# A cross-network kernel's beginning: weight sums off TensorE, weight product ahead of the contractions

### Which function is being tuned?

```python
X = X0
for gw, gb, cw, cb in layers:                      # cw1: 64x39x39, cw2 and cw3: 64x39x64
    H = jnp.einsum('bhd,de->bhe', X0, gw) + gb
    Xn = jnp.einsum('bhd,bmd,ohm->bod', H, X, cw) + cb[None, :, None]
    pools.append(Xn.sum(axis=-1))
    X = Xn
y = jnp.concatenate(pools, axis=-1) @ fcW.T + fcb
```

### Which lines change?

`cw3` comes in another layout, on 128 partitions, half of the fields on each 64. GpSimd multiplies it with `fc3` in one instruction, and VectorE sums it in two. The five chunks of `vt` go to five places in four free PSUM banks, ahead of the first contraction, which no longer has anything between its parts. The first step's order changes: the second spread comes before the weight product, H of step 1 is begun after the first contraction, and GpSimd fills step 1's biases and splits its X0 after unit 1's product, not before the first. `c1` is loaded after X0.

```diff
+        vt_banks, q_bank, y_bank = (*pairs[2], hbank, acc, pairs[2][0]), pairs[2][1], pairs[0][0]
 ...
+            sp.dma_start(fc3_sb[:, :], fc3_in[:, :]).then_inc(fc3_loaded, 16)
             sp.dma_start(sel_raw[:, 0:SELS[0]], sel_in[:, 0:SELS[0]]).then_inc(sel_in_1, 16)
-            sp.dma_start(cw3_vt[:, :], cw3[:, :]).then_inc(cw3_in, 16)
+            sp.dma_start(cw3_sb[:, :, :].rearrange("p h o -> p (h o)"), cw3[:, :]).then_inc(cw3_in, 16)
+            load_x0(0)
             sp.dma_start(c1[0:K, :, :].rearrange("p i o -> p (i o)"), c1_in[:, :]).then_inc(c1_loaded, 16)
-            load_x0(0)
 ...
-            def make_w3():
-                pe.wait_ge(cw3_in, 16)
-                pe.wait_ge(cols_in, 16)
-                for h in range(F):
-                    last = nc.tensor.matmul(w3_bank[0:O, h:h + 1], cw3_vt[:, h * O:(h + 1) * O], fc3, start=True, stop=True)
-                last.then_inc(w3_made, 1)
-
-            def make_vt(c):
-                if c == 0:
-                    pe.wait_ge(cw2_in, 16)
-                wait(pe, vt_copied, c - 1)
-                cut = slice(c * N, min((c + 1) * N, F * O))
-                nc.tensor.matmul(vt_banks[c % 2][0:H3, 0:cut.stop - cut.start], w3t[:, :], cw2_sb[:, cut], start=True, stop=True).then_inc(vt_made, 1)
+            def make_vt():
+                pe.wait_ge(w3_made, 1)
+                pe.wait_ge(cw2_in, 16)
+                for c, bank in enumerate(vt_banks):
+                    if c == CHUNKS - 1:
+                        pe.wait_ge(vt_copied, 1)
+                    cut = slice(c * N, min((c + 1) * N, F * O))
+                    nc.tensor.matmul(bank[0:H3, 0:cut.stop - cut.start], w3t[:, :], cw2_sb[:, cut], start=True, stop=True).then_inc(vt_made, 1)
 ...
             def run_first(step):                       # TensorE
                 n, buf = step.n, step.buf
-                spread_v(buf, 1)
+                contract(step, 0)
+                pe.wait_ge(vt_copied, CHUNKS)
                 pe.wait_ge(const_steps, 3)
+                spread_v(buf, 2)
                 quarter(0, 1, 1)
-                contract(step, 0, make_vt)
-                make_vt(CHUNKS - 1)
                 contract(step, 1)
-                pe.wait_ge(vt_copied, CHUNKS)
-                spread_v(buf, 2)
-                quarter(1, 1, 1)
                 spread_extra(buf, 0)
                 pe.wait_ge(sel_done, 2)
                 spread_v(buf, 3)
+                quarter(1, 1, 1)
                 contract(step, 2)
 ...
-            make_w3()
             pe.wait_ge(sel_done, 1)
             pe.wait_ge(h_rest, QUARTERS)
             spread_v(0, 0)
-            pe.wait_ge(w3_copied, 1)
+            spread_v(0, 1)
+            make_vt()
+            pe.wait_ge(vt_copied, 2)
+            pe.wait_ge(cols_in, 16)
             make_q()
             pe.wait_ge(c1_loaded, 16)
+            pe.wait_ge(vt_copied, 4)
             steps_of(pe, run)
 ...
+            constants()
             for q in range(QUARTERS):                  # VectorE
                 rests(q, pairs[1 + q // 2][q % 2], 0, 0)
+            dve.wait_ge(cols_in, 16)
+            nc.vector.tensor_copy(w3t[:, F:H3], fc2)
+            dve.wait_ge(w3_multiplied, 1)
+            for half in range(2):
+                count = HALF3 - half
+                last = nc.vector.tensor_reduce(w3t[:, half * HALF3:half * HALF3 + count], w3_terms[half * O:(half + 1) * O, 0:count, :], AX_X, ALU.add)
+            last.then_inc(w3_made, 1)
 ...
                 for t in range(UNITS):                 # GpSimd
+                    if step.first and t == 2:
+                        fill(1)
+                        rest_x0(pool, nc.gpsimd, 1, 1)
 ...
-            for buf in range(2):
-                fill(buf)
-            rest_x0(pool, nc.gpsimd, 1, 1)
+            fill(0)
+            pool.wait_ge(fc3_loaded, 16)
+            pool.wait_ge(cw3_in, 16)
+            nc.gpsimd.tensor_tensor(out=w3_terms, in0=cw3_sb[:, :, :], in1=fc3_sb[:, :].unsqueeze(1).to_broadcast([2 * O, HALF3, O]),
+                                    op=ALU.mult).then_inc(w3_multiplied, 1)
```

More of the change, by code:

```diff
@@ L41 @@
 CHUNKS = -(-F * O // N)
+HALF3 = H3 // 2
 EVICTS = 2
@@ L71, in wait, with cin_kernel @@
         eng.wait_ge(sem, value)
-def cin_kernel(nc, x0t, x0h, x0e, gw, gb, c1_in, cw2, cw3, cols, rows, sel_in, h2_dram, vt_dram, out):
+def cin_kernel(nc, x0t, x0h, x0e, gw, gb, c1_in, cw2, cw3, cols, rows, fc3_in, sel_in, h2_dram, vt_dram, out):
     with ExitStack() as ctx:
@@ L94, in cin_kernel @@
         cs = (c1, c2)
-        cw3_vt = sb("cw3_vt", [O, F * O])
+        cw3_sb = sb("cw3_sb", [2 * O, HALF3, O])
+        fc3_sb = sb("fc3_sb", [2 * O, O])
+        vt_sb = sb("vt_sb", [H3, F * O])
         cw2_sb = sb("cw2_sb", [O, F * O])
@@ L106, in cin_kernel @@
         prod = sb("prod", [KB[0], BUFS, 2, TILES, N])
-        prodx = sb("prodx", [max(KX), 2, 2, N])
+        prodx = sb("prodx", [128, 2, 2, N])
         x1_sb = sb("x1_sb", [128, N])
@@ L125, in cin_kernel @@
         acc, hbank = ps[:, 6, :], ps[:, 7, :]
-        w3_bank, q_bank, vt_banks, y_bank = acc, hbank, pairs[2], pairs[0][0]
+        vt_banks, q_bank, y_bank = (*pairs[2], hbank, acc, pairs[2][0]), pairs[2][1], pairs[0][0]
+        w3_terms = prodx[:, :, :, :].rearrange("p l s n -> p (l s n)")[:, 0:HALF3 * O].rearrange("p (h o) -> p h o", o=O)
         cb1, fc1, one_sides = cols_sb[:, 0:1], cols_sb[:, 1:2], cols_sb[:, 2:4]
-        fc3, fc2, cb2 = cols_sb[0:O, 4:5], cols_sb[0:O, 5:6], cols_sb[0:O, 6:7]
+        fc2, cb2 = cols_sb[0:O, 5:6], cols_sb[0:O, 6:7]
         vsel, xsel, at = [[], []], [], 0
@@ L148, in cin_kernel @@
         cw3_in = sem("cw3_in")
+        fc3_loaded = sem("fc3_loaded")
         cw2_in = sem("cw2_in")
@@ L168, in cin_kernel @@
         h_rest = sem("h_rest")
+        w3_multiplied = sem("w3_multiplied")
         w3_made = sem("w3_made")
-        w3_copied = sem("w3_copied")
         vt_made = sem("vt_made")
@@ L286, in _ @@
             sp.wait_ge(vt_copied, CHUNKS)
-            sp.dma_start(vt_dram[:, :], cw3_vt[0:H3, :]).then_inc(vt_stored, 16)
+            sp.dma_start(vt_dram[:, :], vt_sb[:, :]).then_inc(vt_stored, 16)
             sp.wait_ge(vt_stored, 16)
@@ L330, in spread_extra, with contract @@
                                      start=True, stop=True).then_inc(extra_spread, 1)
-            def contract(step, t, between=None):
+            def contract(step, t):
                 layer, j = unit(t)
@@ L343, in contract @@
                                                 start=(j == 0 and i == 0), stop=False)
-                    if between is not None:
-                        between(i)
                 if j == VGROUPS - 1:
@@ L488, in run_first @@
                 n, buf = step.n, step.buf
-                copy_for_pool(step, 1)
+                copy_for_pool(step, 2)
                 act.wait_ge(filled, 4)
                 heads(0, hbank, 1, 1)
[L492 to L496, removed]
+                copy_for_pool(step, 3)
                 heads(1, hbank, 1, 1)
-                copy_for_pool(step, 3)
                 evict_x1(step)
@@ L545, in _ @@
             copy_for_pool(Step(0, 0), 0)
+            copy_for_pool(Step(0, 0), 1)
+            for c, bank in enumerate(vt_banks):
+                act.wait_ge(vt_made, c + 1)
+                cut = slice(c * N, min((c + 1) * N, F * O))
+                nc.scalar.copy(vt_sb[:, cut], bank[0:H3, 0:cut.stop - cut.start]).then_inc(vt_copied, 1)
             act.wait_ge(x0t_1_in, 32)
@@ L614, in constants, with copy_q @@
                                         ALU.mult, ALU.add)
+            def copy_q():
                 dve.wait_ge(q_made, 1)
@@ L623, in run_first @@
                 multiply(step, 1)
-                rests(0, hbank, 1, 1)
+                copy_q()
                 dve.wait_ge(sel_in_2, 16)
@@ L627, in run_first @@
                 multiply(step, 2)
+                rests(0, hbank, 1, 1)
+                multiply_extra(step, 0)
                 rests(1, hbank, 1, 1)
-                multiply_extra(step, 0)
                 multiply(step, 3)
@@ L760 @@
         cols[half, 0], cols[half, 1], cols[half, 2 + side] = p["L0_rec_cb1"], fc[0, :O], 1.0
-    cols[:O, 4], cols[:O, 5], cols[:O, 6] = fc[0, 2 * O:], fc[0, O:2 * O], p["L0_rec_cb2"]
+    cols[:O, 5], cols[:O, 6] = fc[0, O:2 * O], p["L0_rec_cb2"]
+    cw3 = np.zeros((2, O, HALF3, O), np.float32)
+    for half in range(2):
+        count = HALF3 - half
+        cw3[half, :, :count] = p["L0_rec_cw3"][:, half * HALF3:half * HALF3 + count].transpose(2, 1, 0)
+    fc3 = np.repeat(fc[:, 2 * O:], 2 * O, 0)
     rows = np.concatenate([fc[0, 2 * O:], fc[0, O:2 * O], p["L0_rec_cb3"], p["L0_rec_cb2"], p["L0_rec_fcb"]])
@@ L766 @@
         "x0t": x0t, "x0h": x0h, "x0e": x0e, "gw": gw, "gb": gb, "c1": c1,
-        "cw2": p["L0_rec_cw2"].reshape(O, -1), "cw3": p["L0_rec_cw3"].reshape(O, -1),
-        "cols": cols, "rows": rows, "sel": np.stack(sel, 1),
```

(2 more changed lines are left out.)

### Where does the old version spend its time?

How to read it: one execution, slowest core, us unless ns; L and a number is a source line. 1 busy time by engine, 2 the same in 40 slices (tenths; PEclk the granted TensorE clock), 3 DMA queues, 4 the chain that set the end, 5 groups by cost and what they waited for, 6 DMA issues and landing times.

```text
span 992.9 us, 13680 instructions
## 1 busy us (share of the span) xinstructions
PE 961.5 (97%) x4448; PEld 397.3 (40%) x4448; DVE 792.7 (80%) x912; ACT 286.9 (29%) x681; POOL 795.2 (80%) x236
## 2 busy tenths in 40 slices
PE   5778999999999999999999999999999999999997
PEld 4123444444444444444444443444444344444432
DVE  4355888888888888888889888888988888898884
ACT  2221333232232323223232322323332232333211
POOL 2338889888888888888888888888888888888884
PEclk9998999999999999999999999999999999999999
DMA  7433544554554455455445445544554554454340
GB/s 194 141 134 124 207 169 167 219 194 166 193 203 170 168 219 193 159 202 201 167 173 219 190 161 202 200 166 175 219 189 159 205 198 161 182 219 184 147 197 1
DMA packets 27105, 177.14 MB, mean 178 GB/s; under 512 B 3981, under 2 KB 4855, under 8 KB 19148
## 3 DMA queue, kind: packets, MB, share of 16 engines
q1 hardware_dynamic: 27092, 176.97, 48.7%
HBM read 171.45 MB, written 5.51 MB: 178 GB/s over the span
## 4 chain that ended last, share of the span: by engine, by line
PE 92%; issue 4%; POOL 2%; POOLq 1%; ACT 0%; DMA 0%; DVE 0%; SPq 0%
PE ps L342 67%; PE ps L324 10%; PE ps L350 5%; PE ps L311 5%; PE ps L329 4%; POOL prod L702 1%; PE ps L366 1%; POOLq L75 1%; POOL hsplit L688 0%; DMA x0t_sb<-x0t_dram 0%; ACT hpool L470 0%; POOL x0split L205 0%; SPq L271 0%; POOL gbsplit L708 0%; ACT x0split L463 0%
## 5 line engine op out<-in xcount | busy, mean ns | idle before, releaser
L342 PE MATMUL ps<-prod,c 117*64 117x512 f32 (+1 forms) x3072 | 699.2, 603 | 11.1 <-POOL prod L702 11.1
L702 POOL TENSOR_TENSOR prod<-hpool,x0rep 117x1536 f32<-117x1536 f32 (+1 forms) x96 | 381.2, 3989 | 114.8 <-ACT hpool L470 114.8
L702 POOL TENSOR_TENSOR prod<-hpool,h2rep 126x1536 f32<-126x1536 f32 (+2 forms) x96 | 366.5, 3834 | 39.9 <-ACT hpool L470 39.9
L342 PEld LDWEIGHTS ps<-prod,c 117*64 117x64 f32 (+1 forms) x3072 | 216.8, 138 | 395.3 <-issue 374.5
L578 DVE TENSOR_TENSOR prod<-ps,x0rep 117x2048 f32<-117x2048 f32 x96 | 219.3, 2285 | 37.9 <-PE ps L324 36.7
L578 DVE TENSOR_TENSOR prod<-ps,h2rep 117x2048 f32<-117x2048 f32 (+1 forms) x96 | 219.3, 2284 | 26.5 <-PE ps L324 26.5
L470 ACT COPY hpool<-ps 117x512 f32<-117x512 f32 x192 | 106.4, 588 | 455.1 <-PE ps L324 454.4
L324 PE MATMUL ps<-hsplit,sel 104*117 104x512 f32 (+1 forms) x384 | 120.2, 422 | 0.0
L559 DVE TENSOR_TENSOR hsplit<-ps,hsplit 39x256 fp32r<-39x256 f32 x256 | 108.0, 422 | 11.5 <-ACT h3sum L458 5.8
L596 DVE TENSOR_TENSOR prodx<-ps,h2rep 120x512 f32<-120x512 f32 x64 | 41.3, 686 | 81.4 <-PE ps L329 81.4
L455 ACT CAST hsplit<-ps 39x256 fp32r<-39x256 f32 x256 | 93.8, 366 | 10.2 <-PE ps L311 5.2
(11 more groups left out here) (43 smaller groups left out, 235.0 us busy)
## 6 DMA issues: line engine op xcount, KB each, us to landing
h2rep<-h_scratch SPq DMA_DIRECT2D x32, 2016.0 KB
x0rep<-x0h_dram SPq DMA_DIRECT2D x32, 1872.0 KB
h2rep<-h_scratch SPq DMA_DIRECT2D x32, 480.0 KB
x0rep<-x0e_dram SPq DMA_DIRECT2D x32, 468.0 KB
x0t_sb<-x0t_dram SPq DMA_DIRECT2D x64, 156.0 KB, 9.1
h_scratch<-h2full SPq DMA_DIRECT2D x64, 78.0 KB
cw_vt<-cw_dram SPq DMA_DIRECT2D x1, 624.0 KB, 6.3
cw_sb<-cw_dram SPq DMA_DIRECT2D x1, 624.0 KB, 18.7
```

Source lines behind the costliest of these rows:

```text
L342: last = nc.tensor.matmul(acc[side * O:(side + 1) * O, :], weights[0:k, j * TILES + i, :], prod[0:k, t % BUFS, side, i, :], start=(j == 0 ...
L702: nc.gpsimd.tensor_tensor(out=prod[0:k, t % BUFS, 1, own, :], in0=hpool[0:k, t % VGROUPS, :].unsqueeze(1).to_broadcast([k, tiles, N]), in1 ...
```

### How long did it take before?

| what | us |
|---|---|
| median of 3 runs (lowest to highest) | 993.57 (993.31 to 993.88) |
| the profiled execution's own time | 994.67 |
| its span | 992.9 |
| TensorE busy in the span | 961.5 (97%) |
| VectorE / ScalarE / GpSimd busy | 792.7 / 286.9 / 795.2 |
| TensorE busy in 0 to 60 of the span | 39.8 of 60 |
| TensorE busy in 70 to 80 | 4.47 of 10 |
| TensorE busy in 100 to 160 | 60.0 of 60 |

### What did the forecast say?

TensorE was taken to bound the kernel, so step 0's saving reaches the end whole: unit 2 ending at 52.6 to 57 us, 9 to 13.3 sooner than 65.9, gave 982.0 us, 8 times in 10 between 978.0 and 987.0.

### Faster or slower?

New time over old: 0.9865, so faster.

| | before | after |
|---|---|---|
| median us (lowest to highest), 6 runs each | 993.44 (991.38 to 993.88) | 979.82 (977.03 to 982.46) |
| ratio of after to before, 95% interval | | 0.9865 (0.9845 to 0.9885) |
| profiled execution's time / span | 994.67 / 992.9 | 978.42 / 976.6 |
| TensorE busy in the span | 961.5 | 944.7 |
| end of unit 2 of step 0 in the profile | 65.9 | 50.8 |

A forecast was written before the change was run, and what follows sets the result against it.

The forecast's parts named there:

- that start at 26.2: Step 0, weight product: starts at about 26.2 us, when layer 2's weights, issued at 7.3 us, have landed 18.7 later.
- this term: Step 0, ahead of unit 2: GpSimd's 4.53 us product now runs during unit 1; before, TensorE stood 4.07 us for it.
- off the path: Step 0, weight sums: the 39 small products leaving TensorE ran while it had nothing else to do; VectorE's sums there by 21.6.
- between 52.6 and 57 us: Step 0, end of unit 2: 9 to 13.3 us sooner than the 65.9 us of before.
- 34.8 and 6.3: Step 0: the weight product's ten records take 8.6 us and end at 34.8; unit 0 then takes unit 1's old 6.3 us.
- the terms from 41.4 on: Step 0 after unit 0: spread and quarter 1 to 2 us, unit 1, other spreads and quarter 2 to 3, unit 2 some 4.5.
- higher pace in unit 1: Step 0, unit 1: 6.3 us at the slow pace, about half if TensorE has reached its higher clock by then.
- the spreads and quarters ahead of units 1 and 2: Step 0: a spread and a quarter ahead of unit 1, 1 to 2 us; the other spreads and a quarter, 2 to 3 us.
- What follows is unchanged and shifts along: After unit 2 of step 0, up to GpSimd's wait ahead of unit 4: the work stays the same and just comes earlier.
- The prediction's rival: Step 1's first quarter and unit 2: slow TensorE and GpSimd's postponed filling and splitting give about 997 us; chance of slower 0.04.

### Why was the prediction right?

The kernel went from 993.44 to 979.82 us. The main cause: the first step of 32 reaches the end of its third unit 15.2 us earlier in the profile, and the later steps shift along; the weight product ahead of the first contraction and the earlier spread of the third unit do it, not the new place of the weight sums. By the two profiles the 15.2 us are three things:

- **4.3 us of earlier start.** TensorE resumed at 30.16 us, behind GpSimd's splitting of step 1's X0, and now at 25.83, when layer 2's weights land. The prediction put that start at 26.2, from the weights' issue at 7.3 us and their 18.7 us to landing. Right. Two parts of the change each take this wait away. With step 1's X0 and H put back ahead of the first contraction, but behind the weight product, TensorE still started at the landing and the kernel took 979.70 us against 979.82; with the chunks of the weight product put back between the parts of unit 0, and X0 and H left late, it started at the landing too.
- **4.1 us of a lost wait.** TensorE stood 4.07 us for GpSimd's product of unit 2. Its spread now comes before unit 1, and the 4.57 us product runs under unit 1. With that spread alone put behind unit 1 again, a wait of 4.09 us came back and the kernel took 988.65 us. The prediction named this term and sized it rightly. What it did not name is that the pace fell in that wait: unit 2 with its extra took 6.03 us behind it, 6.96 in the run that brought the wait back, and 4.44 without it.
- **6.8 us of the same work in less time** (15.2 less the other two), most of it by TensorE's higher pace. The same 16 records of unit 1 took 6.20 us before and 3.58 after, 2.6 us less. Unit 2 with its extra gave 1.6, by the lost wait just told. The weight product with unit 0 took 16.5 us and 14.35, 2.2 less, and the spreads and quarters gave the other 0.4. Of the 2.2, about 1.2 us is not pace, an estimate: before, four parts and three chunks in turn took 1.90 and 1.86 us each, and such records in a row 1.71. With the chunks of the weight product alone put back between the parts of unit 0, unit 1 took 6.0 us and the kernel 986.93.

The weight sums were rightly taken to be off the path. GpSimd's product took 2.88 us (2.8 expected), VectorE's sums 2.90 (at most 5.6 expected); they end at 19.2 us, and TensorE waits until 25.8. With the sums alone back on TensorE the kernel took 978.50 us. The order of the loads (`c1` behind X0) was not tried by itself.

The middle of the forecast, 982.0 us, was 2.2 above the measured 979.8. The prediction let unit 2 end between 52.6 and 57 us; in the profile it ended at 50.8, outside that range, so the time was better forecast than this step. By its own terms the low end should have been lower: 34.8 and 6.3 are 41.1 and not 41.4, and the low ends of the terms from 41.4 on add up to 52.1 and not 52.6. Two terms came out at their low ends or below. The prediction left open whether TensorE would be at its higher pace in unit 1. The pace rose within unit 0, which took 5.9 us, so unit 1 took 3.6 us, the low end. (The 6.3 us that it calls the slow pace is already a mix: wholly slow, a unit is eight times 0.85 us, or 6.8.) And the spreads and quarters ahead of units 1 and 2, priced at 3 to 5 us together, took 1.03 + 1.54 = 2.57 (40.18 to 41.21 and 44.79 to 46.33), because they too ran at the higher pace.

"What follows is unchanged and shifts along" holds for the wait of 5.5 us at unit 4. The rest of unit 4 behind it took 4.38 us and not 5.39, which is 1.0 us more in the profiled execution; it was 4.26 to 5.20 in the changed kernel's variants, so it is not a lasting part of the gain.

The prediction's rival, a slower end at about 997 us because postponed filling and splitting hold up step 1's first quarter, did not come: GpSimd had split step 1's X0 by 37.0 us, and the quarter ran at 40.74.

The profiled spans differ by 16.3 us and the medians by 13.6: the profiled execution of before is 1.2 us above its median, that of after 1.4 below. The landing of layer 2's weights varied from 25.4 to 29.0 us over the profiles of the changed kernel and its variants, and the profiled execution of it, at 25.7, is near the early end. A late landing reaches the end whole: the profiled time less the start of the weight product is 952.6 us in the changed kernel, 952.3 with the sums back on TensorE, 952.4 with 20 unneeded spreads added ahead of the weight product, and 952.7 with step 1's X0 and H early, its 0.86 us of longer stretch taken off; the start itself went from 25.8 to 29.1. By that, an estimate, the changed kernel's median belongs to a start at about 27.3 us, and there the earlier start is worth 2.9 us and not 4.3.

### What carries over to other kernels?

Where the start of a kernel waits for one transfer, work that stands in that wait is free, and moving it to another engine gains nothing; look instead at what stands behind the landing. Feed the slower engine of a pair one unit ahead, so that its product runs under the other's contraction. The order of the same matrix products can decide when TensorE reaches its higher pace: here weight chunks between the parts of unit 0 went with the lower pace for almost two units, and in one block ahead with a rise within the first. Read the pace from the same instruction's length in two places, and look at it again behind every wait.

### What did the runs show of the hardware?

TensorE's two paces are a factor of two. In the changed kernel two records of unit 0 take 0.85 us (weight loads at 36.10 and 36.95 us) and two of unit 1 0.43 (41.69 and 42.12). The granted clock of 0.50 beside the slow records of the run in which 20 unneeded spreads were added ahead of the weight product is the 1.2 GHz level, 1.00 the 2.4 GHz one. In that run it fell in the pause of 3.2 us between the spreads and the weight product. With 44 such spreads it was 0.50 when they began at 18.08 us, rose to 1.00 at about 21 us, among them, and stayed there through the weight product and unit 0. The Trainium skill, "TensorE: Matmul & The Clock Gate", section "What's actually happening", says that the array runs at half its clock by default and that activity releases it; the run with 44 spreads, which left no pause, agrees (4.00 us for the weight product's nine records against 7.76).

The order of the work mattered as well. From 30.16 to 53.81 us of before, TensorE had no gap, with the weight product's chunks between the parts of unit 0, and its records were slow until about 53 us, near the end of unit 1. In the changed kernel they were slow from 25.83 us, through the whole weight product, and turned fast at about 39 us, within unit 0. With the chunks alone put back between the parts, they were slow from 28.8 to about 54 us, again near the end of unit 1, with waits of 0.5 and 1.0 us in that stretch. Which property of the chunks does that was not tried.

The granted clock can mislead at the start. The stretch from 30 to 40 us of the changed kernel, in the columns busy time by engine, granted clock, DMA:

```profile
30.00:40.00 10.00, 10.00 (x26) 2.74 (x24) 0.72 (x3) 2.34 (x5) 1.39 (x1) 1.00 0.70 249
```

It says 1.00, while the records in it, up to about 39 us, are as slow as those beside 0.50 above. In these traces the column agreed with the lengths only behind the first change that it shows; the lengths of the records are the safer sign.

A copy of the selection rows by VectorE, 480 columns on 128 partitions, took 3.70 us before and 0.41 after. Before, it began at 33.37 while GpSimd's products of units 0 and 1 ran, until 36.79, and ended 0.28 us behind them:

```profile
29.98 6.81 POOL L702 TENSOR_TENSOR prod<-hpool,x0rep 117x1536 f32<-117x1536 f32 x2
...
33.37 3.70 DVE L626 CAST sel<-sel_raw 128x480 fp32r<-128x480 f32 x1
```

After, GpSimd was idle when it ran:

```profile
34.81 0.41 DVE L629 CAST sel<-sel_raw 128x480 fp32r<-128x480 f32 x1
...
35.59 1.39 POOL L211 TENSOR_TENSOR x0split<-x0t_sb,x0split 64x624 fp32r<-64x624 f32 x1 [6.47 <-ACT x0split L464]
```

The Trainium skill, "SBUF — State Buffer", section "SBUF: two separate sides", tells of a port pair that VectorE and GpSimd share, which one of them holds for a whole instruction while the other waits; these rows agree. The copy was not on the path either time.
